# Attention pairs in another order: denominators, maximum turns, half sums and GpSimd's waits

**Profiler page.** The page is one execution under the profiler, slowest core; times in us unless marked ns, Lnnn a source line. Parts: engine busy times, 40 slices in busy tenths (PEclk is TensorE's granted clock), DMA queues, the critical chain, the costliest instruction groups (busy, mean ns, idle before and its releaser), DMA issues.

```text
span 514.6 us, 8608 instructions
## 1 busy us (share of the span) xinstructions
PE 474.6 (92%) x3006; PEld 314.6 (61%) x3006; DVE 391.5 (76%) x605; ACT 302.5 (59%) x456; POOL 370.8 (72%) x326
## 2 busy tenths in 40 slices
PE   8999999989999999999998999999998699998754
PEld 6673657566657565747473747475654487887522
DVE  5887879587879797979887879798887565664275
ACT  4753759566767584847574757575754544444711
POOL 5991676776878887778788888888888455555811
PEclk9989999989999999999999999999999899999977
DMA  8920011020200000000000010000331022211511
GB/s 257 233 49 2 1 34 50 0 83 1 82 1 2 0 4 1 0 3 1 0 12 31 1 33 2 31 1 31 103 95 42 21 73 82 75 54 33 155 51 41
DMA packets 28238, 22.79 MB, mean 44 GB/s; under 512 B 3153, under 2 KB 25239, under 8 KB 28196
## 3 DMA queue, kind: packets, MB, share of 16 engines
q1 hardware_dynamic: 25924, 18.00, 13.6%
q0 software_dynamic: 2272, 4.24, 2.5%
HBM read 14.24 MB, written 8.40 MB: 44 GB/s over the span
## 4 chain that ended last, share of the span: by engine, by line
PE 58%; POOL 22%; DVE 8%; issue 6%; ACT 5%; POOLq 0%; DVEq 0%; ACTq 0%
PE psum L464 11%; PE psum L479 10%; POOL psums L1455 7%; POOL psums L1451 6%; POOL psums L1440 5%; PE psum L443 4%; PE psum L470 4%; PE psum L732 3%; PE psum L716 3%; PE psum L509 3%; PE psum L431 2%; PE psum L705 2%; PE psum L433 2%; PE psum L432 2%; PE psum L707 2%
## 5 line engine op out<-in xcount | busy, mean ns | idle before, releaser
L882 ACT ACTIVATE probs<-psum 128x1024 f32<-128x1024 f32 x128 | 130.5, 1027 | 53.4 <-PE psum L470 46.5
L1094 DVE TENSOR_REDUCE q_top<-psum 128x2 fp32r<-128x1024 f32 x128 | 148.3, 1218 | 5.8 <-PE psum L443 5.2
L479 PE MATMUL psum<-probs,v_now 128*64 128x512 f32 x512 | 116.9, 598 | 0.0
L1440 POOL TENSOR_TENSOR psums<-probs 128x1024 f32<-128x1024 f32 x31 | 75.6, 2440 | 46.7 <-ACT probs L882 25.9
L1455 POOL TENSOR_TENSOR psums<-psums 128x512 f32<-128x512 f32 x62 | 79.1, 1296 | 2.4
L1451 POOL TENSOR_TENSOR psums<-probs 128x1024 f32<-128x1024 f32 x31 | 75.5, 2436 | 3.1 <-ACT probs L882 3.1
L479 PEld LDWEIGHTS psum<-probs,v_now 128*64 128x64 f32 x512 | 36.9, 138 | 62.7 <-issue 58.1
L464 PE MATMUL psum<-kq_hi 64*128 64x512 f32 x256 | 56.1, 431 | 7.8 <-DVE inverse L1118 3.4
L443 PE MATMUL psum<-kq_hi 64*128 64x512 f32 x256 | 53.2, 410 | 3.4 <-DVE inverse L1132 1.6
L875 ACT ACTIVATE inverse<-psum 128x512 f32<-128x512 f32 x32 | 19.1, 596 | 57.3 <-PE psum L497 49.8
L470 PE MATMUL psum<-shift,ones_r 64*128 64x512 f32 x256 | 51.6, 396 | 0.0
(11 more groups left out here) (234 smaller groups left out, 932.0 us busy)
## 6 DMA issues: line engine op xcount, KB each, us to landing
xs_sorted<-sums SPq DMA_DIRECT2D x10, 260.0 KB, 7.7
xs_in<-xs_sorted SPq DMA_DIRECT2D x10, 260.0 KB
y_in<-ys SPq DMA_DIRECT2D x8, 256.0 KB, 4.4
x_in<-in_L_attn_h_dram SPq DMA_DIRECT2D x4, 256.0 KB, 5.8
stage<-in_L_ffn_gate_w_dram SPq DMA_DIRECT2D x8, 128.0 KB, 3.0
acc<-in_L_ffn_gate_w_dram SPq DMA_DIRECT2D x8, 128.0 KB, 3.3
stage<-in_L_ffn_up_w_dram SPq DMA_DIRECT2D x8, 128.0 KB, 3.2
acc<-in_L_ffn_up_w_dram SPq DMA_DIRECT2D x8, 128.0 KB, 3.7
```

The costliest lines, as they stand in the source:

```text
L479: mm = pe.matmul(o[DH * h:DH * h + DH, :], v_now[:, kt, at:at + DH], probs[:, par, kt, h, :], start=(kt == 0), stop=(kt == TB - 1))
L882: act.activation(probs[:, u % 2, kt, :, :], psum[:, bank:bank + 2, :], ACT.Exp, scale=SCALE)\
L1094: dve.tensor_reduce(tops[:, :, qt], psum[:, bank:bank + 2, :], AX.X, ALU.max).then_inc(top_ready, 1)
L1440: pool.tensor_tensor(psums[:, par, :, :], probs[:, par, 0, :, :], probs[:, par, 1, :, :], ALU.add)\
```

**Old kernel.**

- median of three runs: 514.45 us
- time of the profiled execution: 516.31 us
- its span: 514.6 us
- granted TensorE clock, mean: 0.978
- TensorE busy: 474.6 us (92%)
- VectorE busy: 391.5 us (76%)
- GpSimd busy: 370.8 us (72%)
- ScalarE busy: 302.5 us (59%)
- chain that ended last: PE 58%, POOL 22%, DVE 8%, issue 6%, ACT 5%

**Computes.**

```python
xn = _layernorm(x)
# attention: 16 heads of 64
q, k, v = (xn @ Wq), (xn @ Wk), (xn @ Wv)
probs = softmax(q . k * SCALE, over keys)
attn = _layer_norm(xn + (probs . v) @ Wo, gamma, beta)
# mixture of 8 experts (128 -> 256 -> 128), the best 2 of each token
p = softmax(xn @ router_w.T), kept for the top 2 and renormalised
h = silu(xn @ gate_w + gate_b) * (xn @ up_w + up_b)
ffn = sum over experts of p * (h @ down_w + down_b)
out = x + attn + ffn
```

**Patch.** TensorE: the wait ahead of `denominators` asks for one step of the inverse less; the maxima are turned ahead of the output share instead of behind it; b's denominators stand behind one value step instead of two. ScalarE and VectorE: the first keys are rounded and lowered between the two halves of a's sums; the shifts are set ahead of adding the share; the halves of b's sums stand around the first step of a's inverse. The first step of the inverse goes to SBUF (`inv_den`) instead of back into PSUM. GpSimd: the waits for `sums_split` go. VectorE: the wait of `sums_of_last` for `sums_ready` goes, and GpSimd's for `last_sums` with it.

```diff
--- before.py
+++ after.py
@@ -484,7 +484,7 @@
             def denominators(u):
                 bank = den_at(u)
                 if u >= 1:
-                    pe.wait_ge(inv_ready, 2 * u)
+                    pe.wait_ge(inv_ready, 2 * u - 1)
                 if u in WHOLE:
                     pe.wait_ge(sums_ready, 2 * u + 2)
                     for h in range(2):
@@ -605,7 +605,7 @@
                             if g == 10:
                                 pe.wait_ge(table_kept, 1)
                         if u == a and kt == 1:
-                            pe.wait_ge(inv_ready, 4 * g)
+                            pe.wait_ge(inv_ready, 4 * g - 1)
                         if u > a or kt >= 2:
                             pe.wait_ge(probs_ready, 4 * u + kt - 1)
                         scores(u, kt)
@@ -632,10 +632,11 @@
                 for t, half, bank in slices(g):
                     project_v(t, half, bank)
                 if g < END:
-                    pe.wait_ge(top_ready, 4 * b + 8 + 4)
+                    if g < END - 1:
+                        pe.wait_ge(lo_ready, 2 * a + 10)
+                    turn_max(a + 2)
+                    turn_max(b + 2)
                 output_share(g - 1)
-                if g < END - 1:
-                    pe.wait_ge(lo_ready, 2 * a + 10)
                 if 2 <= g <= 4:
                     route_logits(g - 1, 6, 0)
                 if g <= 3:
@@ -646,9 +647,6 @@
                     sum_table()
                 if g == END - 1:
                     turn_group(0)
-                if g < END:
-                    turn_max(a + 2)
-                    turn_max(b + 2)
 
             def pair_values(g):
 
@@ -662,10 +660,9 @@
                 if 2 <= g <= 4:
                     pe.wait_ge(logits_kept, g)
                 values(b, 0)
-                values(b, 1)
                 denominators(b)
-                values(b, 2)
-                values(b, 3)
+                for kt in range(1, TB):
+                    values(b, kt)
 
             def count_slots():
 
@@ -696,7 +693,7 @@
                 if i == 0:
                     pe.wait_ge(biases_put, 32 * E)
                 if i == 1:
-                    pe.wait_ge(inv_ready, 2 * HOST)
+                    pe.wait_ge(inv_ready, 2 * HOST - 1)
                 if i == 2:
                     pe.wait_ge(added, END - 1)
                 if i >= 3:
@@ -919,9 +916,11 @@
                 exponents(b)
                 if a not in WHOLE:
                     round_sums(a, 0)
+                if g < END - 1:
+                    upper(a + 4)
+                if a not in WHOLE:
                     round_sums(a, 1)
                 if g < END - 1:
-                    upper(a + 4)
                     upper(b + 4)
                 for n in range(slices_before(g), slices_before(g + 1)):
                     keep_slice(n)
@@ -1110,12 +1109,11 @@
                 dve.wait_ge(guess_ready, u + 1)
                 if u >= 1:
                     dve.wait_ge(o_ready, u)
-                den = psum[:, den_at(u), :]
-                dve.tensor_tensor(den, den, guess[:, :], ALU.mult).then_inc(inv_ready, 1)
+                dve.tensor_tensor(inv_den[:, :], psum[:, den_at(u), :], guess[:, :], ALU.mult).then_inc(inv_ready, 1)
 
             def invert_more(u):
                 dve.wait_ge(inv_ready, 2 * u + 1)
-                dve.scalar_tensor_tensor(out=inv_den[:, :], in0=psum[:, den_at(u), :], scalar=2.0, in1=guess[:, :],
+                dve.scalar_tensor_tensor(out=inv_den[:, :], in0=inv_den[:, :], scalar=2.0, in1=guess[:, :],
                                          op0=ALU.subtract, op1=ALU.mult).then_inc(inv_ready, 1)
 
             def lower_sums(u, h):
@@ -1132,7 +1130,6 @@
                 dve.tensor_tensor(o_parts[u % 2][:, :], psum[:, o_at(u), :], inv_den[:, :], ALU.mult).then_inc(o_ready, 1)
 
             def sums_of_last():
-                dve.wait_ge(sums_ready, 2 * LAST)
                 dve.wait_ge(probs_ready, 4 * LAST + 2)
                 total, part = psums[:, LAST % 2, :, :], (probs[:, LAST % 2, kt, :, :] for kt in range(TB))
                 dve.wait_ge(den_ready, LAST - 1)
@@ -1182,10 +1179,14 @@
                             maximum(u, qt)
                 if a not in WHOLE:
                     lower_sums(a, 0)
+                if g < END - 1:
+                    lower(a + 4)
+                if a not in WHOLE:
                     lower_sums(a, 1)
                 if g < END - 1:
-                    lower(a + 4)
                     lower(b + 4)
+                if g < END:
+                    set_shifts(a + 2)
                 add_share(g - 1)
                 if 2 <= g <= 4:
                     keep_logits(g - 1, 6, 0)
@@ -1201,15 +1202,14 @@
                     dve.reciprocal(slot_cols[:, 0, :, 0], per_token[:, 2, :]).then_inc(weight_ready, 1)
                 if g <= 3:
                     lower_xt(g)
-                if g < END:
-                    set_shifts(a + 2)
+                if b not in WHOLE:
+                    lower_sums(b, 0)
                 invert(a)
+                if b not in WHOLE:
+                    lower_sums(b, 1)
                 invert_more(a)
                 if g == 1:
                     variances(3)
-                if b not in WHOLE:
-                    lower_sums(b, 0)
-                    lower_sums(b, 1)
                 normalise(a)
                 invert(b)
                 invert_more(b)
@@ -1719,16 +1719,10 @@
                     add_beta(2, B)
                     for i in range(TILES):
                         send_y(i)
-                a, b = 2 * g, 2 * g + 1
-                first_sums(a)
-                other_sums(a)
-                if a not in WHOLE:
-                    pool.wait_ge(sums_split, 2 * splits(a + 1))
-                if b < LAST:
-                    first_sums(b)
-                    other_sums(b)
-                if b not in WHOLE and 2 <= g <= 8:
-                    pool.wait_ge(sums_split, 2 * splits(b + 1))
+                for u in (2 * g, 2 * g + 1):
+                    if u < LAST:
+                        first_sums(u)
+                        other_sums(u)
                 extra(g)
 
             for n, b in enumerate((1, 0)):
@@ -1736,7 +1730,6 @@
                 pool.wait_ge(y_loaded[b], 32)
                 pool.wait_ge(beta_added, B)
                 pool.wait_ge(out_ready, TB * b + TB)
-                pool.wait_ge(last_sums, 3)
                 if n:
                     pool.wait_ge(inv_ready, 2 * UNITS)
                 for slot in range(2):
```

**Outcome.** Run time went up by 3.0%.

The changed kernel takes 530.52 us (median of 10 runs, 527.21 to 534.61) against 514.45 us before (10 runs beside them). The ratio is 1.0304, 95% interval 1.0264 to 1.0344: it is slower, and both the range and the side forecast were missed.

The account below looks back on a forecast made before the run. TensorE was taken to bound the kernel, 92% of the span busy. From 514.4 us, 2.0 us for the tail and 2.6 us for fourteen pairs (estimated 2 to 3) gave 509.8 us, range 506.0 to 513.2 us.

Parts of the forecast that it names:

- the side forecast: Whole kernel: faster by over 0.5% at chance 0.76, within 0.5% at 0.17, slower by over 0.5% at 0.07.
- The keys come about 1 us earlier.: Attention pairs: the new order lowers the keys about 1 us sooner, so up to 0.7 us lost where GpSimd runs late.
- The turn of the maxima ahead of the output share: Attention pairs, TensorE: the wait for lowered keys (0.53 us in one pair) is no longer hidden by the share's 1.8 us.
- The shorter GpSimd chain covers the wait for the split sums.: Attention pairs: GpSimd's dropped 1.47 us wait covers TensorE's 1.11 us wait, though the product is asked for about 0.87 us sooner.
- The last pair: 2.0 us forecast as gain: Last pair, the tail: VectorE's earlier adds (1.15 us) and the earlier last denominators (0.86 us) give 2.0 us.
- 1.15 us: Last pair: VectorE's adds lose their 1.16 us wait for GpSimd's sums; the chain behind is VectorE's own, so 1.15 us.
- The other 0.86 us: Last pair: the last denominators come one value step earlier, and the 3.1 us behind them end the values' shadow: 0.86 us.
- The way to the other side: GpSimd's additions and VectorE's splits and lowerings slow each other; unhidden key waits cost 0.7 us in twelve pairs: 8 us lost.
- the 4.6 us of gain: Whole kernel: the gain set against 8 us lost in the slower case; the forecast sum takes off 2.0 and 2.6 us.
- the bad case: Whole kernel: 8 us lost against 4.6 us won gives 518 us; slower by over 0.5% had chance 0.07.
- The wait for the inverse ahead of the scores: Inside a pair, TensorE: one of the waits the change acts on, 3.4 us in two waits.

**Why the prediction was wrong.**

**The main cause.** The change was forecast to bring 4.6 us and cost 16. GpSimd used to wait for VectorE's split of one unit's sums before it added up the next unit. That wait, 1.47 us in the pair looked at, was read as idle time to be won. It was what kept two engines apart. A split reads both its operands from SBUF, and so do GpSimd's additions; when they meet, the split stands until the addition is through. The 56 splits went from 778 to 1526 ns in the mean, the first of a pair to 2.87 us. The keys are lowered behind it, and TensorE, which now turns the maxima as soon as the keys are there and does the output share only afterwards, waited for them eleven times, 12.8 us together. Most of the loss takes both, the stretched split and the turn ahead of the share. With everything of the change kept and GpSimd waiting for the first half of the split alone (the half wait, below), the kernel took 520.86 us against 519.18 us before the change, a ratio of 1.0037 (1.0010 to 1.0063), where the change stood at 1.0304. With the turn alone put back behind the share, the ratio was 1.0098. Taking GpSimd's waits out of the kernel before, and nothing else, gave 550.45 us against 515.88 us, as there the keys stand behind both stretched halves; the granted clock was lower too (0.961 in the mean against 0.978), and the two aren't told apart.

By the Trainium skill, "SBUF — State Buffer", section "Who interferes with whom", a VectorE instruction with two SBUF inputs contends with a GpSimd instruction that reads SBUF, the later one blocks fully, and one with at most one SBUF input doesn't contend outside the two-port modes. The traces agree: the split that began 0.15 us behind a 2.46 us addition ended 0.56 us after it, and the lowering, with one operand in PSUM, took 1.21 us wholly beside GpSimd's additions and 1.23 us with GpSimd idle (in the kernel with GpSimd's full waits put back).

**"The keys come about 1 us earlier."** This step failed. The lowering was moved ahead of the second half of the split, but still stood behind the first, and that half alone grew by 2.2 us. In the pair looked at the keys came 4.1 us after the end of GpSimd's sums instead of 2.9 us. Even with the half wait they came at 2.75 us, 0.15 us earlier and not 1 us, as the lowering then waited 0.73 us for the keys that ScalarE rounds. TensorE stood 1.10 us in that pair and 12.8 us in all, where up to 0.7 us in a pair with a late GpSimd and nothing elsewhere had been counted. The sum held no term for the meeting of the two engines.

**The turn of the maxima ahead of the output share.** Rightly seen as what uncovers the wait for the keys. On its own in the kernel before it cost 0.9% (519.77 us against 515.88 us). It multiplies the stretch: the share would have hidden much of it.

**"The shorter GpSimd chain covers the wait for the split sums."** TensorE's wait for them grew from 9.4 us in three waits to 15.7 us in seven. GpSimd did begin earlier; VectorE's second half was late instead (1.78 us).

**The last pair: 2.0 us forecast as gain, 1.85 us lost.** Of the gain, 1.15 us was to come from starting VectorE's last adds without waiting for GpSimd's sums. They do start 1.2 us earlier, but they read SBUF twice as well: the first ended 1.07 us after GpSimd's sums, where it had ended 1.25 us after them, so 0.2 us was won. The two adds behind it ran beside GpSimd's output sums; the three took 6.6 us, 3.8 us before, and were done 5.47 us after GpSimd's sums instead of 3.91 us. The other 0.86 us was to come from asking for the last denominators one value step earlier. With the half wait it came: from the first denominators of the pair to the last took 6.40 us, 7.24 us before. In the changed kernel it took 7.53 us. There TensorE had stood 7.20 us ahead of it (5.61 us before), and the granted clock of the stretch was 0.62 of full (0.77 before, 0.73 with the half wait, where TensorE had stood 5.45 us). The half wait has the last pair at 38.2 us (38.8 before), with the last two adds at 2.56 us again. Putting back into the changed kernel the two waits between these adds and GpSimd's sums didn't do it (40.9 us): GpSimd's output sums then fell beside the next VectorE instructions.

**The way to the other side.** It was named, with the right mechanism, and its terms were mis-sized. It counted 0.7 us of waiting for the keys in twelve pairs, 8 us; it was 12.8 us. It kept the 4.6 us of gain, where both the attention pairs (11.9 us) and the last pair (1.85 us) lost. And it took its measure of a meeting from one split of the kernel before, which took 1.10 us beside GpSimd:

```profile
262.97 2.55 POOL L1455 TENSOR_TENSOR psums<-psums 128x512 f32<-128x512 f32 x2
...
264.96 1.10 DVE L1123 SCALAR_TENSOR_TENSOR sums<-psums,sums 128x512 f16<-128x512 f32 x1 [1.63 <-ACT sums L869]
```

That split had caught only the last 0.56 us of an addition, and ended 0.54 us after it. A full meeting costs the rest of the addition: up to 2.97 us for a split in the changed kernel. So 518 us was given as the bad case, and 7% as the chance of any loss over 0.5%.

**What was right.** The wait for the inverse ahead of the scores fell from 3.4 to 0.5 us.

**What stays open.** The first step of the inverse now lands in SBUF, so that the second reads SBUF twice: 691 ns in the mean before, 847 ns after, at most 1.76 us. That is 5.0 us more of VectorE; what it costs the kernel was not tried by itself. Nor were the earlier denominators of the second unit or the new places of its half sums. It isn't known why 0.4% remains with the half wait; its trace has 19.2 us of waits for the split sums in 14 waits, against 9.4 us in three.

**What to carry to other kernels.**

Before a wait between VectorE and GpSimd is taken out, list which VectorE instructions with both operands in SBUF it keeps away from GpSimd's additions, and price a meeting at the whole of GpSimd's instruction, not at the mildest overlap in the trace. The longest instruction of a group tells more than its mean: the splits of the kernel before had a median of 692 ns and a longest of 1524 ns. A wait placed behind only the instruction that others depend on (0.87 us here) can be worth more than either the full wait or none. Reordering and waits belong together: the old full wait in the new order cost 5.2%, the new freedom in the old order 6.9%.

**What the runs showed of the hardware.**

- A VectorE split (128x512, both inputs in SBUF) took 0.69 us with GpSimd idle and up to 3.01 us beside one 128x1024 addition; two in a row took 5.65 us instead of 1.30 us.
- With GpSimd's waits alone taken out, one split took 5.23 us: two additions ran 2.44 and 2.41 us back to back, and by the timeline it ended 0.55 us after the second.
- GpSimd loses less: the addition that began while a split was still running took 2.86 us instead of 2.44 us.
- The same instruction on VectorE, the second step of the inverse, never took over 0.692 us with one operand in PSUM, though many of the 32 ran wholly beside GpSimd's additions; with both in SBUF it took up to 1.76 us.
